# Layer norms of a woven convolution stage, laid out with tokens on partitions

### What is the reference?

```python
def _ln_c(v, eps=1e-06):          # over the 128 channels of each pixel
    m = jnp.mean(v, axis=1, keepdims=True)
    s = jnp.var(v, axis=1, keepdims=True)
    return (v - m) / jnp.sqrt(s + eps)
...
x = x + _L2_conv_ref(_ln_c(x), ...)   # per-image depthwise 5x5 and dilated 3x3, fused by a 1x1
t = _to_tokens(x)
t = t + _L2_ffn_ref(_ln_t(t), ...)    # _ln_t: the same norm, eps 1e-5; y = t @ sign-like weight, quantised
x = _from_tokens(t, x)
x = x + _L3_conv_ref(_ln_c(x), ...)   # begins with a depthwise 3x3
```

### Which lines change?

Each norm is computed with tokens on partitions. The centring product takes the pixels of X as weights, 128 at a time, and `centring` as the moving side, so the centred tile comes out as 3 blocks of 128 tokens x 128 channels. ScalarE squares each block and sums it along the row in the same instruction, into one column of `spread`. Root and inverse are taken of 128x3 numbers. VectorE multiplies the centred tile, straight from PSUM, by the inverse, broadcast along each block. Three transposes turn the result back to channels on partitions, in a bank of its own, and ScalarE copies it to XN or XP. The matmul with ones, the copy `apart` and the wide root and inverse are gone. `PLAN` has new times for all parts; two entries and a new one are shown.

```diff
-    "conv_first": (21.77, 24.52, 33.5, 39.2, 43.6, 48.0, 53.85, 62.55, 69.8, 77.05, 84.3, 90.65),
+    "conv_first": (21.77, 24.57, 33.5, 38.62, 44.4, 47.3, 54.33, 59.33, 74.55, 83.28, 90.54, 97.8),
...
-    "mul": ((50.0, 52.19, 57.99, 61.7, 66.69, 73.94, 81.19, 88.44, 93.64, 101.51, 106.41, 110.16), (70.88, 77.51, 84.76, 92.01, 99.26, 104.41, 108.16, 111.54, 113.91, 115.66, 117.37, 120.49)),
...
+    "out": ((45.32, 54.82, 60.52, 65.52, 70.63, 75.74, 80.74, 87.4, 94.66, 100.76, 106.31, 111.28), (66.24, 71.35, 81.46, 88.12, 95.38, 102.58, 108.93, 110.53, 111.94, 114.58, 118.44, 121.07)),
...
@@ -1765,9 +1766,10 @@
         centring, eps = s.sb("centring", [128, C]), s.sb("eps", [128, 2])
         conv = [s.ps(f"conv{u}") for u in range(2)]
         pre, product = s.ps("pre"), s.ps("product")
-        norms = [Norm(centred=s.ps(f"centred{m}"), spread=s.ps(f"spread{m}"), apart=[s.sb(f"apart{m}{u}", [128, T]) for u in range(2)],
-                      squared=[s.sb(f"squared{m}{u}", [128, T]) for u in range(2)], inverse=[s.sb(f"inverse{m}{u}", [128, T]) for u in range(2)]) for m in range(2)]
-        bias_ps, g_ps, totals_ps = norms[1].spread, conv[0], norms[0].centred
+        norms = [Norm(centred=s.ps(f"centred{m}"), back=s.ps(f"back{m}"), square=s.sb(f"square{m}", [128, CH, C]),
+                      spread=s.sb(f"spread{m}", [128, NT * CH]), root=s.sb(f"root_of{m}", [128, NT * CH]), inverse=s.sb(f"inverse{m}", [128, NT * CH]),
+                      normed=[s.sb(f"normed{m}{u}", [128, CH, C]) for u in range(2)]) for m in range(2)]
+        bias_ps, g_ps, totals_ps = norms[1].back, conv[0], norms[0].centred
         zeroed, step, mean_ready, g_pre, g_ready, bias_pre, pre_ready, act_taken, dve_taken, kernels_ready = map(
             s.sem, ("zeroed", "step", "mean_ready", "g_pre", "g_ready", "bias_pre", "pre_ready", "act_taken", "dve_taken", "kernels_ready"))
         part_ready, filters_ready, filters_rounded, filters_split, f_rounded, f_split, moved, conv_ready, conv_used, inv_ready, root_ready = map(
@@ -1777,9 +1779,8 @@
             s.sem, ("sums_ready", "totals_ready", "centred_ready", "sign_ready", "weight_ready", "product_ready", "y_ready", "ffn_added", "weight_step", "kernel_step"))
...
-        centred_rows, squares_ready, apart_ready, spread_ready, root_ready_of, inverted, normed = (
-            [s.sem(f"{n}{m}") for m in range(2)] for n in (
-                "centred_rows", "squares_ready", "apart_ready", "spread_ready", "root_ready_of", "inverted", "normed"))
+        centred_rows, spread_ready, rooted, inverted, normed, turned_back, stored = (
+            [s.sem(f"{n}{m}") for m in range(2)] for n in ("centred_rows", "spread_ready", "rooted", "inverted", "normed", "turned_back", "stored"))
...
-                    pe.wait_ge(normed[0], t + 1)
+                    pe.wait_ge(stored[0], t + 1)
                     pe.matmul(rows48(product[:, 0:T]), weight[:, :], tile(XN, t), start=True, stop=True).then_inc(product_ready, 1)
 
             def centre(m):
                 for t in range(NT):
-                    yield at["cent"][m][t]
+                    yield at["centred"][m][t]
                     if t == 0 and m == 0:
                         pe.wait_ge(centring_ready, 1)
                         pe.wait_ge(centred_ready, 1)
                     pe.wait_ge((conv_used, ffn_added)[m], t + 1)
                     if t >= 1:
-                        pe.wait_ge(apart_ready[m], t)
-                        pe.wait_ge(squares_ready[m], t)
-                    pe.matmul(rows48(norms[m].centred[:, 0:T]), centring[:, :], tile(X, t), start=True, stop=True).then_inc(centred_rows[m], 1)
-
-            def spreads(m):
-                for t in range(NT):
-                    yield at["var"][m][t]
-                    pe.wait_ge(squares_ready[m], t + 1)
+                        pe.wait_ge(normed[m], t)
+                        pe.wait_ge(spread_ready[m], t)
+                    for j in range(CH):
+                        last = pe.matmul(norms[m].centred[:, j * C:(j + 1) * C], chunk(X, t * CH + j), centring[:, :], start=True, stop=True)
+                    last.then_inc(centred_rows[m], 1)
+
+            def backs(m):
+                for t in range(NT):
+                    yield at["turned_back"][m][t]
+                    pe.wait_ge(normed[m], t + 1)
                     if t >= 1:
-                        pe.wait_ge(root_ready_of[m], t)
-                    pe.matmul(norms[m].spread[:, 0:T], P("ones"), norms[m].squared[t % 2][:, :], start=True, stop=True).then_inc(spread_ready[m], 1)
-
-            return Programs(features(), convolution(), quantiser(), centre(0), spreads(0), centre(1), spreads(1))
+                        pe.wait_ge(stored[m], t)
...
             def squares(m):
                 for t in range(NT):
-                    yield at["sq"][m][t]
+                    yield at["squared"][m][t]
                     act.wait_ge(centred_rows[m], t + 1)
-                    if t >= 2:
-                        act.wait_ge(spread_ready[m], t - 1)
-                    act.activation(norms[m].squared[t % 2][:, :], norms[m].centred[:, 0:T], ACT.Square).then_inc(squares_ready[m], 1)
-
-            def copies(m):
-                for t in range(NT):
-                    yield at["cp"][m][t]
-                    act.wait_ge(centred_rows[m], t + 1)
-                    if t >= 2:
-                        act.wait_ge(normed[m], t - 1)
-                    act.activation(norms[m].apart[t % 2][:, :], norms[m].centred[:, 0:T], ACT.Copy).then_inc(apart_ready[m], 1)
+                    if t >= 1:
+                        act.wait_ge(spread_ready[m], t)
+                    for j in range(CH):
+                        last = act.activation(norms[m].square[:, j, :], norms[m].centred[:, j * C:(j + 1) * C], ACT.Square,
+                                              accum_out=norms[m].spread[:, t * CH + j:t * CH + j + 1])
+                    last.then_inc(spread_ready[m], 1)
 
             def roots(m):
                 for t in range(NT):
                     yield at["root"][m][t]
                     act.wait_ge(spread_ready[m], t + 1)
-                    if t >= 2:
-                        act.wait_ge(normed[m], t - 1)
-                    act.activation(norms[m].inverse[t % 2][:, :], norms[m].spread[:, 0:T], ACT.Sqrt, bias=eps[:, m:m + 1], scale=1.0 / C).then_inc(root_ready_of[m], 1)
-
-            return Programs(features(), make_filters(), signs(), outputs(), *[program(m) for m in range(2) for program in (squares, copies, roots)])
+                    of = slice(t * CH, (t + 1) * CH)
...
             def inverses(m):
                 for t in range(NT):
-                    yield at["rec"][m][t]
-                    dve.wait_ge(root_ready_of[m], t + 1)
-                    dve.reciprocal(norms[m].inverse[t % 2][:, :], norms[m].inverse[t % 2][:, :]).then_inc(inverted[m], 1)
+                    yield at["inverted"][m][t]
+                    dve.wait_ge(rooted[m], t + 1)
+                    of = slice(t * CH, (t + 1) * CH)
+                    dve.reciprocal(norms[m].inverse[:, of], norms[m].root[:, of]).then_inc(inverted[m], 1)
 
             def products(m):
                 for t in range(NT):
-                    yield at["mul"][m][t]
+                    yield at["normed"][m][t]
                     dve.wait_ge(inverted[m], t + 1)
-                    dve.wait_ge(apart_ready[m], t + 1)
-                    dve.tensor_tensor(out_tile(m, t), rows48(norms[m].apart[t % 2][:, :]), rows48(norms[m].inverse[t % 2][:, :]), ALU.mult).then_inc(normed[m], 1)
+                    if t >= 2:
+                        dve.wait_ge(turned_back[m], t - 1)
+                    dve.tensor_tensor(norms[m].normed[t % 2][:, :, :], norms[m].centred[:, 0:T].rearrange("p (n c) -> p n c", c=C),
+                                      along(norms[m].inverse[:, t * CH:(t + 1) * CH], C), ALU.mult).then_inc(normed[m], 1)
 
             return Programs(features(), make_filters(), convolved(), constants(), quantise(), inverses(0), products(0), inverses(1), products(1))
```

More of the change, by code:

```diff
@@ L1687 @@
 PLAN = {
-    "prepare": (0.0, 1.25, 2.02, 2.79, 5.9, 6.67, 20.59, 23.87, 27.87, 32.85, 36.3, 38.55),
-    "take_act": (0.77, 2.59, 4.41, 6.45, 8.27, 10.09, 21.36, 24.64, 31.27, 33.62, 37.07, 39.32),
-    "take_dve": (5.2, 5.9, 6.6, 7.3, 8.0, 8.7, 21.69, 26.55, 28.64, 34.31, 37.07, 39.37),
-    "conv_first": (21.77, 24.52, 33.5, 39.2, 43.6, 48.0, 53.85, 62.55, 69.8, 77.05, 84.3, 90.65),
-    "conv_second": (29.45, 31.25, 36.95, 42.0, 46.4, 50.8, 60.95, 68.2, 75.45, 82.7, 92.75, 97.9),
-    "conv_added": (31.25, 35.55, 38.75, 46.21, 49.38, 52.75, 63.1, 70.26, 78.07, 85.32, 94.55, 100.89),
@@ L1694 @@
-    "product": (53.1, 57.35, 60.2, 66.75, 74.0, 81.25, 88.5, 95.75, 100.9, 103.75, 107.55, 111.37),
[5 rows of a table removed]
```

(74 more changed lines are left out.)

### What does the profiler show before the change?

How to read it: one execution, slowest core, us unless ns; L and a number is a source line. 1 busy time by engine, 2 the same in 40 slices (tenths; PEclk the granted TensorE clock), 3 DMA queues, 4 the chain that set the end, 5 groups by cost and what they waited for, 6 DMA issues and landing times. The chain is left out here.

```text
span 1768.3 us, 32009 instructions
## 1 busy us (share of the span) xinstructions
PE 1426.2 (81%) x10020; PEld 1300.0 (74%) x10020; DVE 1004.5 (57%) x2602; ACT 782.0 (44%) x2078; POOL 527.6 (30%) x707
## 2 busy tenths in 40 slices
PE   3899989999957999728899989898359867279991
PEld 2899989999946999715799978798248534268880
DVE  7555557887335345446655555433368995554562
ACT  4211224444327777516344454665175423454440
POOL 2300027676042555330000004132310000546645
PEclk7899999999978999958899999899669988689995
DMA  7100001110213533210000000132122010023442
GB/s 233 40 1 1 1 13 27 28 27 21 108 36 101 168 105 105 72 29 1 1 1 0 1 1 28 46 97 70 39 59 59 0 72 0 34 84 120 129 118 74
DMA packets 102524, 94.98 MB, mean 54 GB/s; under 512 B 12616, under 2 KB 94164, under 8 KB 100960
## 3 DMA queue, kind: packets, MB, share of 16 engines
q1 hardware_dynamic: 90080, 64.27, 11.9%
q0 software_dynamic: 12288, 28.73, 6.0%
HBM read 46.42 MB, written 36.70 MB: 47 GB/s over the span
## 5 line engine op out<-in xcount | busy, mean ns | idle before, releaser
L1281 POOL DMA_INDIRECT slots<-U,m_slot_at x180 | 175.3, 974 | 441.2 <-DVE m_slot_at L1196 274.0
L1022 PE MATMUL m_pre<-m_xg,m_own 128*128 128x128 f32 x1888 | 258.8, 282 | 20.2 <-ACT m_h L1112 7.4
L1022 PEld LDWEIGHTS m_pre<-m_xg,m_own 128*128 128x128 f32 x1888 | 237.7, 198 | 24.9 <-issue 23.0
L1112 ACT ACTIVATE m_h<-m_pre,m_own 128x128 f32<-128x128 f32 x572 | 163.8, 376 | 58.7 <-PE m_pre L1022 52.5
L1538 PE MATMUL at_mixed<-at_v,at_probs 128*128 128x130 f32 x1296 | 178.0, 276 | 3.1 <-DVE at_normed L1636 2.3
L1538 PEld LDWEIGHTS at_mixed<-at_v,at_probs 128*128 128x128 f32 x1296 | 173.4, 192 | 7.7 <-ACT at_probs L1600 3.6
L1600 ACT ACTIVATE at_probs<-at_scores 128x384 f32<-128x384 f32 x216 | 104.9, 490 | 147.2 <-PE at_scores L1554 144.8
L1613 DVE TENSOR_REDUCE at_peaks<-at_sampled 128x1 f32<-128x512 f32 (+1 forms) x180 | 112.8, 635 | 59.3 <-PE at_sampled L1521 58.7
L1290 POOL DMA_INDIRECT U<-results,m_slot_at x108 | 103.2, 956 | 133.1 <-DMA results<-m_y 67.9
L1034 PE MATMUL m_out<-out_a,m_h 128*128 x744 | 100.4, 279 | 0.3 <-issue 0.2
L1049 PE MATMUL m_turned<-params_sb,U 128*128 128x128 f32 x108 | 23.4, 338 | 90.6 <-DVE U L1266 54.5
(11 more groups left out here) (383 smaller groups left out, 3501.5 us busy)
## 6 DMA issues: line engine op xcount, KB each, us to landing
m_x_in<-slots SPq DMA_DIRECT2D x62, 256.0 KB
results<-m_y SPq DMA_DIRECT2D x62, 256.0 KB
slots<-zeros SPq DMA_DIRECT2D x3, 2048.0 KB, 15.7
l_queries<-l_parts SPq DMA_DIRECT2D x256, 18.0 KB, 1.8
slots<-U,m_slot_at POOLq DMA_INDIRECT x180
dc_down_high<-dc_f_high POOLq DMA_DIRECT2D x8, 312.0 KB, 5.6
dc_down_low<-dc_f_low POOLq DMA_DIRECT2D x8, 312.0 KB, 8.9
X<-in_x SPq DMA_DIRECT2D x4, 576.0 KB, 5.4
```

The costliest lines, as they stand in the source:

```text
L1022: last = pe.matmul(pre[n % 2][:, c * 128:(c + 1) * 128], own[n % RING][:, c * 128:(c + 1) * 128], xg[n % RING][:, :], start=True, stop=True)
L1112: last = act.activation(h[n % HELD][:, c * 128:(c + 1) * 128], pre[n % 2][:, c * 128:(c + 1) * 128], act_func, bias=own[n % RING][:, HID + ...
L1281: pool.indirect_dma_start(slots[b], bass.IndirectOffsetOnAxis(ap=slot_at[b][k][:, n:n + 1], axis=0), tokens[b][:, n, :], None).then_inc(la ...
```

### What were the times without the change?

| | before |
|---|---|
| median of the runs | 1770.72 us |
| profiled execution, its own time | 1770.11 us |
| its span | 1768.3 us |
| busy over the span: PE, DVE, ACT, POOL | 1426.2, 1004.5, 782.0, 527.6 us |
| mean granted TensorE clock | 0.899 |
| first and last inverse of the woven stage (L2076) start at | 1344.6 and 1435.6 us |
| last convolution product (L1831) begins at | 1397.4 us |
| first product of the next stage (L2150) starts at | 1439.77 us |

### What happened to the run time?

Faster: a run takes 1.7% less time than it did.

The kernel takes 1740.62 us, the median of 8 runs (1736.12 to 1742.41), where the kernel before, run beside it, takes 1771.52 us (8 runs). The ratio is 0.9825, with a 95% interval of 0.9814 to 0.9836: 31 us less. The profiled execution took 1739.55 us, its span is 1737.7 us.

A forecast was written before the change was run, and what follows sets the result against it. The prediction took VectorE to bound the woven stage, with TensorE full behind it: convolution ending near 1404 us plus a 16 us tail ends the stage near 1420 instead of 1439, 19 us less, giving 1752 us, range 1744 to 1764.

The forecast's parts named there:

- The main cause: Woven stage, up to 1440 us: VectorE is the limit; more than half its work is wide inverses, 61.1 us in all.
- the 56 us: VectorE, woven stage: narrowing 24 inverses removes about 24 x 2.35 = 56 us, not all won because TensorE is full.
- ScalarE was no limit: ScalarE, woven stage: squares, tiny root and copy out add near 2 us per tile, some 50 us in all, not a limit.
- What follows the convolution: After the convolution: VectorE's 41 us backlog shrinks to the chain of the last norms, estimated at 16 us.
- TensorE at the lower clock, 0.65 granted: Chain of the last norms: the 16 us estimate assumed TensorE at 0.65 granted, as in the last stretch before.
- TensorE is itself full, and the convolution can't end much before its present 1398 us: Convolution, 1340 to 1400 us: TensorE sets its end; with 6 us more work it ends near 1404 us.
- 0.6 us more per convolution tile, some 6 us in all: TensorE, convolution: loses the product with ones, gains three transposes and centring in three pieces; net 0.6 us more per tile.
- The forecast of the gain, 19 us: Woven stage: it ends near 1420 instead of 1439 us, 19 us less.
- The fear of the long chain: Convolution: four-engine chain with single centred and back buffers stalls TensorE; kernel takes 1778 us; slower by over 0.2%: chance 0.05.

### Why was the prediction wrong in size, though right in cause?

**The main cause, forecast and shown.** Before the change VectorE's load bounded the woven stage, and the change takes the wide inverses off it: 24 of 2.545 us became 24 of 0.172 us, 61.1 us in all became 4.1. With only the inverse made narrow (3 of its 384 columns, the others left as the root), in the old layout and order, the kernel took 1742.14 us (ratio 0.9848), nearly the 1740.62 us (0.9825) of the whole change. With 24 wide reciprocals that nobody reads put back into the new kernel it took 1782.08 us. The Trainium skill, in "VectorE: DVE Perf Modes", section "Walkthrough: the 8-slice pipeline in each mode", says that Reciprocal runs as a hardware divide that is repeated, with a count of 8. No run here shows the repeats; the traces show 2.545 us for 128x384, against 0.557 us for a product of the same size.

**That the 56 us are not all won.** Right: 57 us left VectorE and 31 us left the kernel. What stands behind VectorE is TensorE: with the transposes back done twice, 7 us more TensorE work, the next stage began 5.2 us later. ScalarE was no limit, as forecast: it was busy for 12.8 to 14.0 us of each 20 from 1340 to 1400 us.

**What follows the convolution.** Right in size. The prediction said that 41 us behind the last convolution product would shrink to 16; with 1393.2 us as the last one and the next stage at 1410.1 it is 17 us. Its premise of TensorE at the lower clock, 0.65 granted, did not hold for most of them: the granted clock was 1.00, the upper level, up to 1405 us, and 0.62 in the next 5 us, after TensorE had been busy for 2.72 of the 5 us before. And with only the inverse made narrow, the same part took 20 us with the clock at 1.00 up to 1410 us. So that 16 comes so near is in part luck.

**Wrong: "TensorE is itself full, and the convolution can't end much before its present 1398 us".** This is the first of two steps that failed. It rested on a single stretch of 20.00 busy us out of 20. Its neighbours are not full; these are the stretches of the kernel before on either side of it (us, then busy us of TensorE, its weight loads, VectorE, ScalarE and GpSimd, then the granted clock):

```profile
1340.00:1360.00 20.00, 18.39 (x86) 14.80 (x85) 19.73 (x26) 10.42 (x24) 3.36 (x7) 1.00 0.64 129
...
1380.00:1400.00 20.00, 18.08 (x77) 13.24 (x75) 19.83 (x23) 8.15 (x18) 0.00 (x0) 1.00 0.00 0
```

TensorE stood idle for 1.6 and 1.9 us there, with VectorE at 19.7 and 19.8. Between 1335 and 1400 us the profile gives 1.6 us of TensorE's waits to VectorE and 1.9 to ScalarE's squares. That VectorE stood behind these, too, is shown by the run with nothing but the inverse made narrow, so with TensorE's old work and ScalarE's: all three of its stretches show 20.00, and from the end of the first convolution tile to the end of the last it takes 67.8 us, where the kernel before took 1397.2 - 1324.8 = 72.4 us. VectorE had held the convolution up by 4.6 us.

The stretches with the narrow inverse:

```profile
1340.00:1360.00 20.00, 20.00 (x94) 16.68 (x93) 13.88 (x33) 9.64 (x22) 2.42 (x5) 1.00 0.60 120
1360.00:1380.00 20.00, 20.00 (x92) 16.29 (x91) 10.19 (x27) 9.82 (x21) 0.00 (x0) 1.00 0.00 1
1380.00:1400.00 20.00, 20.00 (x77) 13.75 (x76) 11.53 (x34) 13.78 (x30) 0.00 (x0) 1.00 0.00 1
```

**Wrong: "0.6 us more per convolution tile, some 6 us in all" for TensorE.** This is the second failed step, and its sign was wrong. (Taken over all 12 tiles, 0.6 us each would be 7 us, not 6.) Starts in TensorE's timeline give the prices, at the full granted clock. The kernel before, a product with ones (the sum of the squares) and then two centring products, each product leaving two records:

```profile
1368.84 0.81 PE L1880 MATMUL dc_spread<-dc_squared,params_sb 128*128 128x384 f32 x2
1369.48 1.45 PE L1872 MATMUL dc_centred<-X,dc_centring 128*128 128x384 f32 x4
1370.77 0.81 PE L1860 MATMUL dc_product<-U,dc_weight 128*128 128x384 f32 x2
```

The kernel after, centring of two tiles and the transposes back of two:

```profile
1362.18 1.50 PE L1874 MATMUL dc_centred<-dc_centring,X 128*128 128x128 f32 x12
1363.52 0.82 PE L1884 MATMUL dc_back<-params_sb,dc_normed 128*128 128x128 f32 x6
1364.09 0.42 PE L1832 MATMUL dc_conv<-dc_f_high,dc_filters_high 128*128 128x384 f32 x1
```

Before, a norm cost TensorE 0.64 us for the ones and 1.29 / 2 = 0.645 us for centring, 1.29 us in all. After, it costs 1.34 / 2 = 0.67 us for centring in three pieces and 0.57 / 2 = 0.285 us for the three transposes, 0.955 us in all: 0.33 us less per norm, 24 x 0.33 = 8 us less, not 6 more. The old layout, run in the new order with a narrow inverse, took 75.2 us for the convolution, from the end of its first tile to that of its last, against 68.3 us in the new layout: 7 us. By the prices it should be 6.5, as 19 centrings and 18 products with ones lie in that stretch, and in the new layout 19 centrings and 16 turns back. The Trainium skill, in "TensorE: Matmul & The Clock Gate", section "Part 4: PE-mode transpose", gives about 275 ns for a 128x128 bf16 transpose in a kernel. This case's transposes are float32; as records they agree (median 273 ns), but they overlap, and one starts every 0.1 us.

**The sum.** Predicted were a convolution that ends near 1404 us, a tail of 16 us, and 1752 us. Measured are 1393, 17 and 1740.6. The forecast of the gain, 19 us, misses 31 us by the 11 us at the convolution's end: 5 us by which VectorE had held it up, and 6 us of work that did not come. The 8 us that TensorE saved instead do not show there, because the new order is a third effect, which the prediction had no term for. With a narrow inverse in the old layout it lengthens the convolution by 7 us, as three more norms are woven into it, and shortens what follows by 3; the new layout takes the 7 us back, and ends up at 68.3 us, where the old layout in the old order needs 67.8. With the wide inverse in the old layout the new order makes the kernel slower (1784.56 us, ratio 1.0071 to the kernel before).

**The fear of the long chain.** The prediction's way to a slower kernel, that single buffers and the fixed order leave TensorE waiting in the convolution, did not come about. Within the convolution TensorE waited for 1.4 us, ahead of a product with the quantised weight, until ScalarE had copied its input out. Ahead of the centring products it sat idle for 2.2 us in the whole stage until VectorE's product freed their bank, none of it before the convolution's end.

### What carries over to other kernels?

When an engine's relief uncovers the next one, price that next engine's new and old work from the starts of neighbouring records in a timeline, not from their durations or their count, and look at every stretch between the two ends before calling it full. Where VectorE is the limit, a reciprocal of a tile whose partitions all hold the same values is worth shrinking: here 57 us of VectorE's time hung on values that were the same on all 128 partitions. A fixed order made for one set of durations is a change of its own; run the old work in the new order before crediting the layout.

### What did the runs show of the hardware that was not expected?

- A plain float32 product of 128 columns leaves two records, and three such products hold TensorE for 0.67 us, practically as long as one product of 384 columns (0.645 us). Loading the image as weights, in three pieces, cost next to nothing here.
- A float32 transpose leaves one record and holds TensorE for 0.1 us, a little under half of such a product (0.67 / 3 = 0.22 us).
- A square with a sum along the row leaves a second record on ScalarE of 0.21 us beside the first of 0.28 us. Within a tile such pairs follow at 0.25 us, as in this timeline of the kernel after:

```profile
1391.70 0.28 ACT L1950 ACTIVATE dc_square<-dc_centred 128x128 f32<-128x128 f32 x1 [0.18 <-PE dc_centred L1874]
...
1391.87 0.19 ACT L1950 ACTIVATION_READ_ACCUMULATOR dc_square<-dc_centred 128x1 f32 x1
...
1391.96 0.27 ACT L1950 ACTIVATE dc_square<-dc_centred 128x128 f32<-128x128 f32 x1
```
